# Each attention of a four-layer transformer kernel and the FFN behind it, put into one block

## The diff under test

`attention` takes the FFN as an argument. The FFN function allocates its tiles and semaphores and returns an object, whose parts are put behind, and in places inside, the engine programs of the attention; the pair is one block. `x_final` waits for an item's last write, `scores_done` for the banks of the scores. `attention` keeps its own work. The two routed FFNs now have one bank each for logits and ranks instead of two, and the fourth group's root is taken between stores. The layer 3 copy of `x` into the rows to be sorted is done by four DMAs on SyncE's queue instead of ScalarE. To make room in SBUF, two weights of layer 0 live only until its FFN is over, and `pairs` of the gated FFN shares the storage of the attention's `exps`.

```diff
-def attention(nc, r, L, blanks=None):
+def attention(nc, r, L, ffn, blanks=None):
...
-        exps = several(EB, "exps", [T, H, S])
+        exps_all = sb("exps", [T, EB * H * S])
+        exps = [exps_all[:, H * S * i:H * S * i + H * S].rearrange("p (h s) -> p h s", s=S) for i in range(EB)]
...
+        def x_final(engine, n):
+            engine.wait_ge(front_taken, fronts(n + 5))
+        def scores_done(engine):
+            engine.wait_ge(shifted, 2 * NB)
+        following = ffn(nc, r, ctx, x_final, scores_done, exps_all)
...
             def _(sp):
+                if blanks is not None:
                     blank_rows(sp, r, blanks, blanked)
+                following.sync(sp)
...
             def _(pool):
...
+                    if t == NB + 1:
+                        following.gpsimd_in_drain(pool)
...
+                following.gpsimd(pool)
...
             def _(dve):
...
+                following.vector(dve)
...
             def _(act):
...
+                    if t > NB:
+                        following.scalar_in_drain(act, t - NB)
...
-                act.wait_ge(front_taken, fronts(NB + 4))
+                following.scalar(act)
...
             def _(pe):
...
+                    if t > NB:
+                        following.tensor_in_drain(pe, t - NB)
+                following.tensor(pe)
```

In the quantized linear no work stands inside the drain's steps; its programs follow those of the attention, with one wait in front of the statistics and one on TensorE:

```diff
                     after(dve, scales_ready, n - 1)
+                    x_final(dve, n * G + G - 1)
                     norm.take_moments(order, n % 2, [r.x[:, n * G + k, :] for k in range(G)])
...
+            scores_done(pe)
             m.transpose(b_wd[:, 0:D], wd, r.ident[:, :]).then_inc(wdT_psum, 1)
```

The gated FFN:

```diff
-        b_xnT, b_logits, b_rank, b_total = r.bank[0:2], r.bank[2:4], r.bank[4:6], r.bank[6]
+    b_xnT, b_logits, b_rank, b_total = r.bank[0:2], r.bank[2], r.bank[3], r.bank[4]
...
+        def gpsimd_in_drain(self, pool):
+            for i in range(NG - 1):
+                norm.take_rstd(pool, i, i)
         def gpsimd(self, pool):
-                for i in range(NG):
-                    norm.take_rstd(pool, i, i)
             for i in range(NG):
                 pool.wait_ge(placed, i + 1)
                 sort.scatter(g_, i, scattered)
+                if i == 0:
+                    norm.take_rstd(pool, NG - 1, NG - 1)
...
             def moments(i):
+                x_final(dve, i * G + G - 1)
                 norm.take_moments(order, i, [r.x[:, n, :] for n in tiles(i)])
...
             moments(0)
             moments(1)
             moments(2)
             normalise(0)
-                moments(3)
             normalise(1)
             shift(0)
             normalise(2)
             choose(0)
-                normalise(3)
-                place(0)
-                for i in range(1, NG):
-                    shift(i)
-                    choose(i)
-                    place(i)
+            shift(1)
+            place(0)
+            choose(1)
+            shift(2)
+            place(1)
+            choose(2)
+            place(2)
+            moments(3)
+            normalise(3)
+            shift(3)
+            choose(3)
+            place(3)
...
+        def scalar_in_drain(self, act, step):
+            if step == 2:
+                self.take_xnT(act, 0)
+            if step == 3:
+                self.take_xnT(act, 1)
...
+        def scalar(self, act):
+            self.take_exps(act, 0)
+            self.take_xnT(act, 2)
+            self.take_exps(act, 1)
+            self.take_exps(act, 2)
+            self.take_xnT(act, 3)
+            self.take_exps(act, 3)
...
+        def tensor_in_drain(self, pe, step):
+            if step == 1:
+                scores_done(pe)
+                pe.wait_ge(r.big_loads, 16 * BIG_LOADS)
+                self.turn_xn(pe, 0)
+            if step == 2:
+                self.logit(pe, 0)
+                self.turn_xn(pe, 1)
+        def tensor(self, pe):
+            self.logit(pe, 1)
+            self.turn_xn(pe, 2)
+            self.rank(pe, 0)
+            self.logit(pe, 2)
+            self.rank(pe, 1)
+            self.rank(pe, 2)
+            self.turn_xn(pe, 3)
+            self.logit(pe, 3)
+            self.rank(pe, 3)
...
```

The switch FFN has the same `gpsimd_in_drain`, `scalar_in_drain` and `tensor_in_drain` (without the wait for `big_loads`), starts TensorE behind the drain with `rank(0)`, and has:

```diff
+        def sync(self, sp):
+            for i in range(NG):
+                x_final(sp, i * G + G - 1)
+                sp.dma_start(sort.rows[:, four(i), D:2 * D], r.x[:, four(i), :]).then_inc(x_copied[i], 16)
...
-        attention(nc, r, 1, blanks=r.gf_scratch)
-
+        attention(nc, r, 1, quantized_linear, blanks=r.gf_scratch)
         clear_semaphores(nc)
-        quantized_linear(nc, r)
-        attention(nc, r, 2, blanks=r.sf_scratch)
-        gated_ffn(nc, r)
-        attention(nc, r, 3)
-        switch_ffn(nc, r, out)
+        attention(nc, r, 2, gated_ffn, blanks=r.sf_scratch)
+        attention(nc, r, 3, functools.partial(switch_ffn, out))
```

More of the change, by code:

```diff
@@ L8 @@
+import functools
 from contextlib import ExitStack
@@ L211, in allocate @@
     r.L0_Wr = sb("L0_Wr", [D, 8])
-    r.L0_W1 = sb("L0_W1", [D, 8, F0])
-    r.L0_W2 = sb("L0_W2", [128, 8, C0, D])
     r.L2_W13 = sb("L2_W13", [D, 8, 2, 256])
@@ L411, in sb @@
             return ctx.enter_context(nc.sbuf_tensor("raw_" + name, shape, dt))
+        self.L0_W1, self.L0_W2 = sb("L0_W1", [D, 8, F0]), sb("L0_W2", [128, 8, C0, D])
         self.qkv = sb("qkv", [D, 9, D])
@@ L556, in _ @@
                                  (r.fp6_weight.x[:, :, :].rearrange("p b w -> p (b w)"), a["L1_ffn_weight"]),
-                                 (r.L0_W1[:, :, :], a["L0_ffn_W1"].rearrange("e d f -> d e f")),
-                                 (r.L0_W2[:, :, :, :], a["L0_ffn_W2"].rearrange("e (c p) d -> p e c d", p=128)),
+                                 (raw.L0_W1[:, :, :], a["L0_ffn_W1"].rearrange("e d f -> d e f")),
+                                 (raw.L0_W2[:, :, :, :], a["L0_ffn_W2"].rearrange("e (c p) d -> p e c d", p=128)),
                                  (r.tau[:, :], a["condB_tau"].partition_broadcast(128))):
@@ L787, in fronts, with _ @@
             return max(0, t + 4)
+        def x_final(engine, n):
+            engine.wait_ge(front_taken, fronts(n + 5))
+        def scores_done(engine):
+            engine.wait_ge(shifted, 2 * NB)
+        blanked = sem("blanked") if blanks is not None else None
+        following = ffn(nc, r, ctx, x_final, scores_done, exps_all)
         with nc.Block() as block:
[L790 to L794, removed]
+            @block.sync
+            def _(sp):
+                if blanks is not None:
                     blank_rows(sp, r, blanks, blanked)
+                following.sync(sp)
             @block.gpsimd
@@ L1098, in step @@
                         after(pool, hidden_psum, K * (n - 1))
-                        g_.tensor_copy(w1[u][:, 0, :], r.L0_W1[:, chosen, :]).then_inc(w1_ready[0], 1)
+                        g_.tensor_copy(w1[u][:, 0, :], raw.L0_W1[:, chosen, :]).then_inc(w1_ready[0], 1)
                     n = t - 1
@@ L1168, in step @@
                         after(dve, hidden_psum, K * (n - 1))
-                        v.tensor_copy(w1[u][:, 1, :], r.L0_W1[:, chosen, :]).then_inc(w1_ready[1], 1)
+                        v.tensor_copy(w1[u][:, 1, :], raw.L0_W1[:, chosen, :]).then_inc(w1_ready[1], 1)
                     if isinstance(t, int) and t == -1:
@@ L1281, in step @@
                             for c in range(C0):
-                                last = m.matmul(b_out[k][:, 0:D], hidden[u][k][:, c, :], r.L0_W2[:, e, c, :], start=False, stop=(c == C0 - 1))
+                                last = m.matmul(b_out[k][:, 0:D], hidden[u][k][:, c, :], raw.L0_W2[:, e, c, :], start=False, stop=(c == C0 - 1))
                         last.then_inc(out_psum, 1)
                 sweep(pe, step, FIRST, LO, HI, LAST)
[L1288 to L1392, removed]
-                        last = m.matmul(b_y[:, D * k:D * k + D], xdT[:, k, :], wdT[:, :], start=False, stop=(k == G - 1), skip_group_check=True)
-                    last.then_inc(y_psum, 1)
@@ new lines, with quantized_linear, sb, sem @@
+class Following:
+    def gpsimd_in_drain(self, pool):
+        pass
+    def scalar_in_drain(self, act, step):
+        pass
+    def tensor_in_drain(self, pe, step):
+        pass
+    def sync(self, sp):
+        pass
+def quantized_linear(nc, r, ctx, x_final, scores_done, spare):
+    def sb(name, shape, dt=F32):
+        return ctx.enter_context(nc.sbuf_tensor("ql_" + name, shape, dt))
+    def sem(name):
+        return signal(ctx, nc.semaphore("ql_" + name))
+    NBL = D // MX_BLOCK
+    norm = Norm(nc, ctx, "ql_norm", G, r, buffers=2)
+    acts = [Fp6(sb, f"act{p}", G * NBL) for p in range(3)]
+    tokens = [f.x[:, :, :].rearrange("p (g b) w -> p g (b w)", g=G) for f in acts]
+    wd = r.fp6_weight.x[:, :, :].rearrange("p b w -> p (b w)")
+    xdT, wdT = sb("xdT", [D, G, T]), sb("wdT", [D, D])
+    order_s, pool_order_s = sem("dve_order"), sem("pool_order")
+    wdT_psum, wdT_ready = sem("wdT_psum"), sem("wdT_ready")
```

(78 more changed lines are left out.)

1008 lines of the change are left out of this document (499 added, 509 removed).

## What the kernel has to compute

```python
x = x + L1_attention(layernorm(x), ctx, tau, delta)   # 16 heads of 8 features, 77 keys
x = x + L1_ffn(layernorm(x))   # both operands rounded to an FP6 grid with scales per block of 32, then x @ W.T + b
x = x + L2_attention(layernorm(x), ctx, tau, delta)
x = x + L2_ffn(layernorm(x))   # top 2 of 8 experts per token, silu(h1 * h3), hidden 256, then one more linear map
x = x + L3_attention(layernorm(x), ctx, tau, delta)
x = x + L3_ffn(layernorm(x))   # top 1 of 4 experts per token, relu, hidden 512
```

## Baseline

| what | value |
|---|---|
| time, median of 3 runs | 797.88 us |
| the profiled execution, its own time | 794.67 us |
| its span in the profile | 793.0 us |
| mean granted clock of TensorE | 0.833 of full speed |
| TensorE matmul busy | 556.9 us, 70% |
| VectorE busy | 494.0 us, 62% |
| ScalarE busy | 360.0 us, 45% |
| GpSimd busy | 411.0 us, 52% |
| attention 1, last item written, to the quantized linear's first statistics | 270.98 us, 272.57 us |
| attention 3, last item written, to the switch FFN's first statistics | 701.26 us, 702.55 us |
| switch FFN's expert slots, first turn | 742.67 us |

### Its profile

The page is one execution under the profiler, slowest core; times in us unless marked ns, Lnnn a source line. Parts: engine busy times, 40 slices in busy tenths (PEclk is TensorE's granted clock), DMA queues, the critical chain, the costliest instruction groups (busy, mean ns, idle before and its releaser), DMA issues. The chain is left out here.

```text
span 793.0 us, 16050 instructions
## 1 busy us (share of the span) xinstructions
PE 556.9 (70%) x5295; PEld 458.2 (58%) x5296; DVE 494.0 (62%) x1306; ACT 360.0 (45%) x912; POOL 411.0 (52%) x516
## 2 busy tenths in 40 slices
PE   1673598966999612769997500999646999954496
PEld 1573598944777512546775500888534677743496
DVE  5754666669988188399882750455457898646032
ACT  2141365526778400167785100555315678730263
POOL 3412243357875256568753474366606777526244
PEclk9895699998999855689999555999979699975598
DMA  3386000069940000496000012222130000002231
GB/s 98 107 251 182 0 2 0 0 102 171 167 78 2 2 0 0 113 229 140 3 2 2 18 54 57 59 74 78 34 107 0 2 2 2 2 2 81 70 97 43
DMA packets 55911, 48.17 MB, mean 61 GB/s; under 512 B 5192, under 2 KB 49934, under 8 KB 55835
## 3 DMA queue, kind: packets, MB, share of 16 engines
q1 hardware_dynamic: 51678, 39.81, 23.2%
q0 software_dynamic: 3872, 7.40, 2.7%
q10 hardware_dynamic: 288, 0.02, 0.0%
HBM read 20.19 MB, written 28.13 MB: 61 GB/s over the span
## 5 line engine op out<-in xcount | busy, mean ns | idle before, releaser
L810 POOL TENSOR_TENSOR at_exps<-at_exps,at_rtotal 128x1232 f32<-128x1232 f32 x48 | 107.9, 2247 | 68.6 <-DVE at_rtotal L865 68.3
L884 ACT ACTIVATE at_pT<-banks 77x512 f32<-77x512 f32 x192 | 103.7, 589 | 31.9 <-PE banks L939 31.9
L939 PE MATMUL banks<-ident,at_exps 128*77 128x128 f32 x768 | 108.3, 286 | 6.6 <-ACT at_pT L884 3.9
L939 PEld LDWEIGHTS banks<-ident,at_exps 128*77 128x77 f32 x768 | 87.6, 152 | 33.6 <-issue 25.9
L851 DVE TENSOR_REDUCE at_mx<-banks 128x16 f32<-128x1232 f32 x48 | 68.7, 1431 | 28.7 <-PE banks L1012 28.4
L857 DVE TENSOR_TENSOR at_exps<-banks,at_mx 128x616 f32<-128x616 f32 x96 | 72.2, 794 | 1.6
L864 DVE TENSOR_REDUCE at_total<-at_exps 128x16 f32<-128x1232 f32 x48 | 68.4, 1426 | 2.6 <-ACT at_exps L919 2.6
L919 ACT ACTIVATE at_exps<-at_exps 128x616 f32<-128x616 f32 x96 | 64.3, 718 | 4.7 <-DVE at_exps L857 4.7
L1485 POOL DMA_INDIRECT gf_y_rows<-gf_y,gf_target x46 | 45.3, 984 | 40.3 <-DVE gf_y L1597 28.9
L946 PE MATMUL banks<-at_pT,at_v_wide 77*32 77x128 f32 x1536 | 62.5, 282 | 0.0
L1009 PE MATMUL banks<-at_k_wide,at_qT 32*128 32x308 f32 x384 | 40.9, 496 | 23.3 <-DVE at_exps L857 12.6
(11 more groups left out here) (394 smaller groups left out, 1356.6 us busy)
## 6 DMA issues: line engine op xcount, KB each, us to landing
gf_scratch<-blank SPq DMA_DIRECT2D x19, 520.0 KB, 12.7
sf_scratch<-blank SPq DMA_DIRECT2D x9, 1028.0 KB, 19.1
gf_rows<-gf_scratch SPq DMA_DIRECT2D x23, 130.0 KB, 2.2
sf_rows<-sf_scratch SPq DMA_DIRECT2D x19, 128.5 KB, 2.1
L_W<-in_L_ffn_W SPq DMA_DIRECT2D x1, 2048.0 KB, 10.1
L_W<-in_L_ffn_W SPq DMA_DIRECT2D x2, 1024.0 KB, 8.2
gf_pairs<-gf_y_rows SPq DMA_DIRECT2D x4, 512.0 KB, 6.0
L_We<-in_L_ffn_We SPq DMA_DIRECT2D x1, 1024.0 KB, 7.0
```

The costliest lines, as they stand in the source:

```text
L810: p_.tensor_tensor(e[:, :, :], e[:, :, :], spread(rtotal[n % 2][:, :], 2, S), ALU.mult).then_inc(probs_ready, 1)
L884: s.activation(pT[:, Q4 * k:Q4 * k + Q4, :], b_pT[k % 2][0:S, :], ACT.Copy).then_inc(pT_ready, 1)
L939: last = m_.transpose(b_pT[k % 2][0:S, T * i:T * i + T], exps[n % EB][:, Q4 * k + i, :], r.ident[:, :])
```

## On the chip

The edit saved 3.5% of the run time.

| | before | after |
|---|---|---|
| time, median | 798.19 us (4 runs) | 770.48 us (4 runs) |
| lowest to highest | 793.88 to 801.56 | 767.87 to 772.76 |
| span of the profiled execution | 793.0 us | 768.7 us |
| its own time | 794.67 us | 770.33 us |
| mean granted clock | 0.833 | 0.846 |

The ratio is 0.9653 (95% interval 0.9619 to 0.9687): 27.7 us less, with 25 to 30 in the interval. TensorE's busy time hardly moved (556.9 to 554.2 us), VectorE's neither (494.0 to 497.3). The same work is done, and less waiting lies between it.

The account below looks back on a forecast made before the run. Nothing was held saturated where the change acts: engines idle in attention drains, and what follows waits. Gains of 11 + 10 + 6 = 27 us take 797.9 to 771 us, range 762 to 783.

Parts of the forecast that it names:

- The quantized linear, forecast 11 us: Quantized linear after attention 1: statistics move ahead, roots follow GpSimd's last attention work, so the pipeline shifts about 11 us.
- The switch FFN, forecast 10 us: Switch FFN after attention 3: 16 serial stores start near 706 us instead of 717.4; drain stretches 3 us; gain 10 us.
- The gated FFN, forecast 6 us: Gated FFN after attention 2: 32 stores start sooner, but first exponential waits for ScalarE and a longer choice follows; gain 6 us.
- The stretch of the drain: Switch FFN's drain: two turns at about 1.1 us each and one logit of about 2 us stretch it by 3 us.
- The rival: Both routed drains: in-order TensorE stalls on GpSimd's and VectorE's operand, each growing 13.7 us, giving 814 us; slower given 0.03.

## Afterwards

### Why the prediction was right

**The main cause.** Forecast were 771 us and a fall of 27 us; measured were 770.48 us and 27.7 us. The cause is that the FFN's statistics, normalising and, in the quantized linear, the first group's search for its scales run while VectorE would stand idle in the attention's drain. It is shown by taking the overlap away alone: with the blocks still merged, but VectorE made to wait for the sixteenth item and the pieces inside the drain put behind it, the kernel took 796.64 us beside 796.40 us for the kernel before on the same chip, and VectorE's gap of 13.2 us was back.

**The quantized linear, forecast 11 us.** The step was that GpSimd, and not VectorE, sets how far the pipeline moves, since its first root can only follow its own last attention copy; GpSimd's gap was 11.2 us. In the trace this copy ended at 265.19 us and the root began at 265.16 us. Relative to the last item the root moved from 3.1 us behind to 8.1 us ahead, and the last addition from 54.7 us behind to 43.5: 11.2 us, the whole gap. The stretch to attention 2 fell by 10.3 us only (56.0 to 45.7), because from that addition to the next block's first statistics it took 2.2 us instead of 1.2. The clearing of the semaphores stands between these two now, and stood ahead of the quantized linear before; the forecast left it out. With only this pair early the time was 788.92 us against 796.64 with none, 7.7 us by the medians, and 10.4 us below the kernel before by the ratio.

**The switch FFN, forecast 10 us.** The step was that the row of 16 stores paces what follows, so that only their start counts, and that 3 us of added TensorE work are paid in the drain. The first store came 1.7 us behind the last item instead of 16.2 (forecast: 1.5), the drain grew by 3.1 us, and the stores took 1.2 us longer with the root between them: 14.5 - 3.1 - 1.2 = 10.2 us; the traces differ by 10.1 us from the gated FFN's last addition to the end. Two runs that differ only in this pair measured 10.7 us by the medians and 9.1 by the ratios. Not all of the 14.5 us is overlap: merged but started late, the first store already came 14.0 us behind the last item.

**The gated FFN, forecast 6 us.** The forecast gave no sum for this figure, only two reasons why it is less than the switch FFN's: the first exponential waits for ScalarE to leave the drain, and a longer choice follows. Both are in the trace. The first exponential began at 427.42 us, 0.2 us behind the last item, and VectorE waited 1.76 us for it; the first store came 2.9 us later behind the last item than in the switch FFN. That the size came out is in part luck. The first store came 4.6 us behind the last item instead of 16.6 (12.0 us), the drain grew by 3.3 us and the stores' row by 1.2. What is left, 7.5 us, was cut to 6.2 by 0.6 us in the attention ahead of the drain and 0.7 us between the last store and the last addition. Starting this pair late alone took 778.19 us, 7.7 us more. Of these, 3.2 us lay in a final linear map that ran at the lower clock level, as it did neither before nor after the change, and 1.7 of them came back in attention 3; without these 1.5 us the run agrees with the 6.2.

**The stretch of the drain, right in sum, wrong in parts.** The forecast was 3 us, from two turns at 1.1 us and a logit at 2 us, which add up to 4.2; it did not say what takes the difference. The parts are times at the lower clock (granted 0.50 where the turn of 1.08 us stands, from 292 to 294 us of the trace before). In the drain the granted clock was 1.00 (681 to 690 us of the trace after): the turns took 0.63 us each and the logit 1.03 (switch) and 1.06 (gated). A wait filled up the rest, which the forecast had only in its rival: TensorE stood 1.09 us (switch) and 1.36 us (gated) before the first turn, until VectorE had normalised its operand. Work and wait together are 3.4 and 3.7 us, and the drains grew by 3.1 and 3.3 us. That this met the forecast of 3 us is luck.

**The rival.** The strongest way to slower was that TensorE, executing in order, stalls on these operands for a whole gap in both drains, for 814 us. The stall exists, at a tenth of that size.

**What the forecast did not see.** That the turns and the logit in the drain are worth little. With them moved behind the drain and the statistics left early, the kernel took 770.82 us against 770.48. TensorE bounds the drain (before the change it was busy for 12.46 of 12.90 us of it), so work put there delays the last item by nearly what it saves behind it: without it the drains were 3.3 us (gated) and 3.1 us (switch) shorter, and the way from the last item to the first store 3.3 and 4.9 us longer. By the traces that is no gain in the gated pair and 1.8 us in the switch pair. The total does not show the 1.8 us, but attention 3 happened to run 1.7 us faster in the trace without the pieces, and the intervals are 2 to 3 us either way, so they are neither shown nor excluded.

### What to carry to other kernels

Where a pipeline drains, look for the engine that is free, and move the work of this engine into the drain first; here that gave nearly all of the gain. Work for the engine that still bounds the drain gave 0 us in one pair and 1.8 us at most in the other. Size such a change at what follows: where a row of equal stores or an in-order pipeline waits behind, the gain is the shift of its first element, less what is added inside it. Merging two blocks by itself brought nothing here that the total shows; to know that, make the merged kernel wait as the old one did, and time it. Then check in its trace that the stages you did not touch ran as before: here one of them ran 4.8 us longer and the next 1.9 us shorter, at another clock.

### What was not expected of the hardware

**VectorE held up beside GpSimd.** At the start of each routed FFN's program, VectorE sets some small constants. Before, they ran beside an idle GpSimd. Now they fall beside GpSimd's scaling of the last probabilities. The timeline of the changed kernel, attention 3:

```profile
674.36 2.28 POOL L821 TENSOR_TENSOR at_exps<-at_exps,at_rtotal 128x1232 f32<-128x1232 f32 x1
674.38 0.15 DVE L448 TENSOR_SCALAR sf_sort_base<-iota 128x4 f32<-128x4 f32 x1
674.40 0.07 DVE L447 MEMSET sf_sort_run<- 128x16 f32 x1
674.44 2.23 DVE L449 TENSOR_SCALAR sf_sort_limits<-iota 128x16 f32<-128x16 f32 x1
676.59 0.16 DVE L450 TENSOR_SCALAR sf_sort_first<-iota 128x19 f32<-128x19 f32 x1
```

The constant on line 449, 16 elements wide, took 2.23 us instead of 0.17, and ended as GpSimd's scaling did. The one on line 448, 4 elements wide and started 0.02 us behind GpSimd's, took 0.15 us and was not held. With the FFN started late, beside an idle GpSimd, line 449 took 0.17 us again. In attention 2 another small one took 2.31 us instead of 0.24:

```profile
411.12 2.31 DVE L1529 TENSOR_SCALAR gf_sort_rows<-iota,gf_lane 128x16 f32<-128x16 f32 x1
411.15 2.25 POOL L821 TENSOR_TENSOR at_exps<-at_exps,at_rtotal 128x1232 f32<-128x1232 f32 x1
```

The Trainium skill's page "SBUF — State Buffer", section "SBUF: two separate sides", says that VectorE and GpSimd share a pair of ports as an exclusive lock, which VectorE needs only in a mode that uses two ports or with two inputs in SBUF: whoever starts first has it for a whole instruction, and the other blocks. The length of the wait agrees: both VectorE instructions ended within 0.03 us of GpSimd's, 2.1 us late. The order does not settle it: in attention 2 the held instruction is recorded 0.03 us ahead of GpSimd's. Whether these instructions ran in such a mode no row shows. The statistics begin 2.1 us later for it, and the 1.09 and 1.36 us for which TensorE waited before its first turn are in that chain. VectorE's order of work is in it too: in attention 3 the first group's root was ready at 679.57 us, but VectorE took the third group's statistics first and began to normalise at 680.66 us. Whether setting the constants before the attention, or normalising the first group earlier, would win the wait back was not tried.

**TensorE's clock depends on where work falls.** The windows (length, busy time of PE, PEld, DVE, ACT and POOL, granted clock, DMA share, GB/s) show a turn of four tiles at both levels. Before, in the quantized linear, with the engine idle for 19.6 us ahead of it, it took 1.08 us:

```profile
292.00:294.00 2.00, 1.08 (x4) 0.71 (x4) 1.90 (x6) 0.22 (x1) 0.51 (x1) 0.50 0.00 0
```

After, in the drain of attention 3, with TensorE busy for 7.75 of 9 us, it took 0.63 us:

```profile
681.00:690.00 9.00, 7.75 (x96) 6.47 (x97) 4.39 (x27) 4.26 (x10) 1.32 (x3) 1.00 0.01 4
```

The gated FFN's last 15.2 us were granted 0.76 in the kernel before and in the changed kernel, 0.66 with the turns behind the drain, and 0.50 in the three kernels that start the gated FFN late. This moved that stretch by about 3 us, and part of it came back in the next stage. So single traces of these kernels differ by some 2 us for reasons outside the change: start to the last item of attention 1 lay between 271.0 us (before) and 273.8 us (only the quantized linear early) in the six traces, where the kernels do the same work.
